# Turning K with VectorE's block transposes and SBUF-to-SBUF copies instead of TensorE transposes

## The chip, the cores and the metric

One core of a Trainium2 chip runs the whole program in one launch. The metric is device time in microseconds (us). The kernel before takes 240.83 us, the median of 3 runs (240.41 to 241.09). TensorE is called PE, ScalarE ACT, VectorE DVE, GpSimd POOL, and SyncE, which issues most DMAs, SP.

## The reference, cut to what matters

A small Perceiver decoder of two layers works on `x`, 2 x 32 latent tokens of width 512, in float32. The change concerns the cross attention of layer 1, whose keys and values come from `ctx_4096`, 2 x 512 tokens:

```python
x = x + _L0_xattn_ref(_layernorm(x), ctx_4096, ...)     # quantised product
x = x + _L0_attn_ref(_layernorm(x), ...)                # 32 heads of 16
x = x + _L0_ffn_ref(_layernorm(x), ...)                 # router, 16 experts, shared expert
x = x + _L1_xattn_ref(_layernorm(x), ctx_4096, ...)     # below
x = x + _L1_attn_ref(_layernorm(x), ...)
x = x + _L1_ffn_ref(_layernorm(x), ...)

def _L1_xattn_ref(hidden_states, cross_attention_states, attention_mask, Wq, Wk, Wv, Wo, q_norm_w, k_norm_w):
    q = (hidden_states @ Wq.T).reshape(bsz, q_len, H, HD).transpose(0, 2, 1, 3)              # H = 32, HD = 128
    k = (cross_attention_states @ Wk.T).reshape(bsz, kv_len, KVH, HD).transpose(0, 2, 1, 3)  # KVH = 8
    v = (cross_attention_states @ Wv.T).reshape(bsz, kv_len, KVH, HD).transpose(0, 2, 1, 3)
    q, k = _rmsnorm(q, q_norm_w), _rmsnorm(k, k_norm_w)     # k, v repeated 4 times
    scores = jnp.einsum('bhqd,bhkd->bhqk', q, k) * scale + attention_mask
    probs = jax.nn.softmax(scores, axis=-1)
    out = jnp.einsum('bhqk,bhkd->bhqd', probs, v)
    return out.transpose(0, 2, 1, 3).reshape(bsz, q_len, H * HD) @ Wo.T
```

## The kernel before

K and V of the 1024 context tokens depend on nothing that the latents go through, so their products are cut up and put wherever PE would otherwise wait in layer 0. There are 32 units, each one context tile (128 tokens) by 512 columns of K or V: units 0 to 7 make half of V, units 8 to 23 are the 16 key units (two weight parts of 8 tiles), units 24 to 31 make the other half of V. A unit has four quarters of three matmuls, because float32 operands are split into a high and a low part. `FILL` says how many of the 128 quarters stand at each named place of the program; `rest` is the long run of them ahead of layer 1's attention, with nothing else to do on PE. A unit uses PSUM bank 0 or 1 in turn, so that unit u waits until unit u-2 has been copied out.

A key unit goes through five engines' hands. ACT copies it from PSUM to one of three buffers `kn` (L1124) and takes its square sums per head (L1132). POOL raises them to -1/2 (L1327, L1331). DVE scales the four heads (L770). PE turns it with four transposes through PSUM bank 2 (L375), and ACT copies the result to `kT` (L1115). `turned(n)` in `fill` places these transposes.

Each engine works strictly in the order in which its program is written, and that order sets what stands behind what: `evac(name)` is the share of ACT, DVE or POOL in the quarters of a place. `split(i)` (L1148 on ACT, L780 on DVE) makes the high and low parts of piece i of the weights. Pieces 14, 15 belong to the second K part, 16, 17 to the second V part. SP loads layer weights as 34 items of 1 MB through a ring of 5 slots; item i waits until item i-5 has been used.

Of the kernel before, what the change touches and what calls it, by code (L numbers as in the profile page):

```python
# [18 lines left out]
BF16 = mybir.dt.bfloat16  # L19
# [4 lines left out]
P = 128  # L24
# [26 lines left out]
SLOT = 2048  # L51
# [9 lines left out]
FILL = [("start", 4), ("start2", 4), ("start3", 6), ("quant", 4), ("quant2", 10), ("mix", 7), ("mix2", 1), ("ln1", 1), ("heads", 3), ("soft1", 6), ("pv1", 3),  # L61
        ("ln2", 9), ("ln2b", 1), ("route", 0), ("ffn1", 2), ("ffn2", 0), ("ffn3", 3), ("ffn4", 2), ("ln3", 5), ("ln3b", 1), ("q0", 5), ("rest", 47), ("last", 4)]


WARM = [("first", 33), ("norm4", 5), ("turn4", 3), ("soft2", 9), ("pv2", 1), ("lo", 3), ("move", 2), ("norm5", 5), ("turn5", 3), ("rank", 2)]
# [3 lines left out]
K_FIRST = TILES  # L69
FILL_TO = {}  # L70
# [18 lines left out]
kv_unit_done kraw_ready kms_ready kms_eps rk_ready kn_ready kT_psum kT_ready v_ready  # L89
# [7 lines left out]
def build(nc, x_d, cst_d, fb_d, rw_d, ctx_d, kv_d, items_d, mask_d, late_d, ag_d, l1w_d, out_d):  # L97
    with ExitStack() as ctx:
# [45 lines left out]
        ACT_SPLIT_AFTER = {4: (13,), 18: (16,), 21: (17,)}  # L144
        DVE_SPLIT_AFTER = {14: (14, 15), 18: (16,), 21: (17,)}
# [8 lines left out]
        o7 = o5 + SLOT + L_N  # L154
        last_w = [lw[:, o:o + WIDE].rearrange("p (a n) -> p a n", n=HALF) for o in (o7, o4)]
# [82 lines left out]
        def turned(n):  # L238

            return key_of(n // 4 - 3) if n % 4 == 1 else None  # L240
# [31 lines left out]
        def _(sp):  # L272
# [42 lines left out]
            load_raw(16)  # L315
            load_raw(17)
# [24 lines left out]
        def _(pe):  # L341
            def fill(name):
# [4 lines left out]
                for n in range(n0, n1):  # L347
# [16 lines left out]
                    chi, clo = (v[:, 512 * kc + P * c:512 * kc + P * c + P] for v in hi_lo["c", b])  # L364
# [279 lines left out]
            for k in range(NU + 3):  # L644
                if k < NU:
# [3 lines left out]
                    elif k:  # L649
                        pe.wait_ge(s["v_ready"], KUNITS - 2 + k)  # L650
# [800 lines left out]
```

## Time and profile before

| what | value |
|---|---|
| median of 3 runs | 240.83 us |
| profiled execution | 242.2 us |
| span of the profile | 240.3 us |
| PE busy | 230.8 us (96%) |
| DVE, ACT busy | 112.7 us (47%), 114.6 us (48%) |
| POOL busy | 29.5 us (12%) |
| DMA | 52.86 MB, mean 220 GB/s |

The span is what the traced instructions cover; the profiled execution took 1.9 us more than that, and 1.4 us more than the median. PE's busy share counts matmuls that overlap in its pipeline, so the chain of waits is read beside it. The DMA engines run near 420 GB/s while items are streamed in (about 72 to 125 us) and are idle in most of `rest`.

### The profile page before, as it was taken

The page shows a single profiled execution, that of the slowest core. Times are in us where ns is not written, and L with a number is a line of the kernel's source. Part 1 is how long each engine was busy: PE and PEld are TensorE (multiplying, and loading weights), DVE is VectorE, ACT ScalarE, POOL GpSimd, SP SyncE. Part 2 cuts the span into 40 slices and gives each one's busy share as a digit, 9 for nine tenths or more (in the row PEclk, how much of TensorE's full clock was granted, in tenths as well). Part 3 has the DMA queues.
Part 4 walks back from the last instruction along what each step waited for, and adds up shares of the span by engine and source line. Part 5 has one row for each costly group of instructions (what it writes and reads, how often), then busy time and mean ns, then how long its engine had stood idle before and what let it go on. Part 6 is the DMA issues. An engine that isn't in the chain of part 4 may idle for free.

```text
span 240.3 us, 4424 instructions
## 1 busy us (share of the span) xinstructions
PE 230.8 (96%) x1725; PEld 156.1 (65%) x1725; DVE 112.7 (47%) x331; ACT 114.6 (48%) x320; POOL 29.5 (12%) x49
## 2 busy tenths in 40 slices
PE   5999999999999999999898999999999999999993
PEld 5878767778544465733486888875776767755551
DVE  1989816635496320624242420015562726066862
ACT  4579243745751241534389853135566566401210
POOL 1000011233202020331222330000000000000000
PEclk9999999999999999999999999999999999999999
DMA  6999948918798999989990001005999000013000
GB/s 210 363 399 421 419 179 274 382 49 344 262 338 326 426 428 419 423 271 386 420 390 8 0 4 44 0 0 174 390 422 380 40 0 0 3 38 140 5 3 22
DMA packets 12357, 52.86 MB, mean 220 GB/s; under 512 B 1264, under 2 KB 4720, under 8 KB 7344
## 3 DMA queue, kind: packets, MB, share of 16 engines
q1 hardware_dynamic: 11824, 51.72, 56.4%
q10 hardware_dynamic: 512, 0.85, 1.0%
q8 instruction: 14, 0.23, 0.4%
q14 instruction: 7, 0.06, 0.1%
HBM read 52.44 MB, written 0.13 MB: 219 GB/s over the span
## 4 chain that ended last, share of the span: by engine, by line
PE 82%; DMA 9%; DVE 3%; ACT 3%; issue 2%; DVEq 0%; ACTq 0%
PE ps L366 35%; DMA ring<-in_items 7%; PE ps L670 6%; PE ps L651 6%; PE ps L627 5%; PE ps L418 4%; PE ps L518 4%; PE ps L606 3%; PE ps L568 3%; PE ps L661 3%; PE ps L375 3%; PE ps L395 2%; DMA kT<-in_kv 2%; PE ps L640 2%; PE ps L727 1%
## 5 line engine op out<-in xcount | busy, mean ns | idle before, releaser
L366 PE MATMUL ps<-wsp,cts 128*128 128x512 f32 x372 | 93.2, 400 | 0.0
L366 PEld LDWEIGHTS ps<-wsp,cts 128*128 128x128 f32 x372 | 67.8, 188 | 16.4 <-issue 2.1
L1013 DVE CUSTOM_DVE_ANT_0 r<-ps,kn 128x512 f32<-128x512 f32 x16 | 11.1, 691 | 29.2 <-PE ps L651 29.2
L770 DVE TENSOR_SCALAR kn<-kn,sc 128x128 f32<-128x128 f32 x64 | 13.9, 281 | 13.7 <-POOL sc L1331 13.7
L1280 ACT ACTIVATE r<-r,sc 128x512 f32<-128x512 f32 x16 | 11.6, 724 | 16.1 <-DVE sc L1013 16.1
L1132 ACT ACTIVATE ksq<-kn 128x128 f32<-128x128 f32 x64 | 19.0, 298 | 0.5
L1137 ACT ACTIVATE V<-ps 128x512 f32<-128x512 f32 x16 | 9.3, 594 | 16.6 <-PE ps L366 16.6
L670 PE MATMUL ps<-r,V 128*128 128x128 f32 x128 | 17.0, 277 | 0.1
L1331 POOL TENSOR_TENSOR sc<-sc 128x4 f32<-128x4 f32 x16 | 16.6, 1038 | 1.3
L651 PE MATMUL ps<-kT,r 128*128 128x512 f32 x32 | 16.5, 603 | 0.0
L670 PEld LDWEIGHTS ps<-r,V 128*128 128x128 f32 x128 | 15.5, 192 | 0.5 <-ACT r L1289 0.5
L518 PE MATMUL ps<-ring,xT 128*64 128x512 f32 x64 | 14.8, 598 | 0.7 <-DMA ring<-in_items 0.7
L606 PE MATMUL ps<-ring,xT 128*64 128x512 f32 x64 | 14.6, 599 | 0.7 <-DMA ring<-in_items 0.7
L1124 ACT ACTIVATE kn<-ps 128x512 f32<-128x512 f32 x16 | 9.5, 595 | 10.5 <-PE ps L366 10.5
L661 PEld LDWEIGHTS ps<-cst,r 128*128 128x128 f32 x64 | 7.8, 141 | 8.8 <-issue 4.6
L1115 ACT ACTIVATE kT<-ps 128x512 f32<-128x512 f32 x16 | 9.4, 587 | 7.0 <-PE ps L375 7.0
L1357 POOL TENSOR_TENSOR sc<-sc 128x1 f32<-128x1 f32 x2 | 1.1, 554 | 89.5 <-DVE sc L812 89.5
L1132 ACT ACTIVATION_READ_ACCUMULATOR ksq<-kn 128x1 f32 x64 | 12.0, 187 | 0.0
L1327 POOL TENSOR_SCALAR sc<-sc 128x4 f32<-128x4 f32 x16 | 4.2, 264 | 61.1 <-ACT ksq L1132 60.2
L627 PE MATMUL ps<-ring,lastw 128*64 128x256 f32 x96 | 11.0, 383 | 0.0
L375 PE MATMUL ps<-cst,kn 128*128 128x128 f32 x64 | 9.6, 273 | 0.7 <-ACT kT L1115 0.7
L1289 ACT ACTIVATE r<-ps 128x512 f32<-128x512 f32 x16 | 9.3, 579 | 2.2 <-PE ps L661 2.1
(227 smaller groups left out, 297.3 us busy)
## 6 DMA issues: line engine op xcount, KB each, us to landing
ring<-in_items SPq DMA_DIRECT2D x32, 1024.0 KB, 9.0
lastw<-in_l1w SPq DMA_DIRECT2D x5, 1024.0 KB, 11.9
kT<-in_kv SPq DMA_DIRECT2D x9, 256.0 KB, 7.1
V<-in_ctx SPq DMA_DIRECT2D x2, 1024.0 KB, 9.9
kT<-in_kv SPq DMA_DIRECT2D x4, 512.0 KB, 10.5
lastw<-in_items SPq DMA_DIRECT2D x2, 1024.0 KB, 7.5
r<-in_fb SPq DMA_DIRECT2D x1, 1408.0 KB, 5.8
V<-in_kv SPq DMA_DIRECT2D x2, 512.0 KB, 9.8
```

The source lines that it names most:

```text
L366: mm = pe.matmul(unit_bank(u), a, w, start=(kc == 0 and q == 0), stop=(kc == KC - 1 and q == 2))
L375: mm = pe.transpose(ps[:, 2, P * j:P * j + P], kn[:, ki % 3, P * j:P * j + P], ident)
L518: mm = pe.matmul(ps[T * h:T * h + T, n, :], xT[:, 2 * a + k, :], w[:, k, h, :], start=(a == 0 and k == 0), stop=(a == 1 and k == 1))
L606: mm = pe.matmul(ps[T * h:T * h + T, (3, 4, 6, 7)[m], :], xT[:, 2 * a + k, :], w[:, k, h, :], start=(a == 0 and k == 0), stop=(a == 1 and ...
L627: mm = pe.matmul(halves(7)[h], otx[:, GH * g + j, :], w[:, j, 256 * h:256 * h + 256], start=(g == 0 and j == 0), stop=(g == KVH - 3 and j ...
L651: pe.matmul(bank(SBANKS[k % 3]), qTx[:, g, b, :], kT[:, g, b, :], start=True, stop=True).then_inc(s["sx_done"], 1)
L661: mm = pe.transpose(ps[:, (2, 5)[u % 2], P * j:P * j + P], pb[u % 3][:, P * j:P * j + P], ident)
L670: mm = pe.matmul(ps[:, 3 + u % 2, 0:P], V[:, g // 4, 4 * b + j, HD * (g % 4):HD * (g % 4) + HD], ptb[u % 2][:, P * j:P * j + P], start=(j ...
L770: ins = dve.tensor_scalar(cols, cols, rk[v % 2][:, g:g + 1], None, ALU.mult)
L1132: ins = act.activation(ksq[:, head], kn[:, k % 3, head], ACT.Square, scale=float(HD ** -0.5), accum_out=kms[k % 2][:, g:g + 1])
L1280: act.activation(pb[u % 3], pb[u % 3], ACT.Exp, bias=pmx[:, u:u + 1], scale=-1.0, accum_out=psm[:, u:u + 1]).then_inc(s["pexp_done"], 1)
L1331: pool.tensor_tensor(rk[k % 2], kms[k % 2], nhalf, ALU.pow).then_inc(s["rk_ready"], 1)
```

## The change

Line numbers of the kernel after are those of the second listing of order rows. The transposes of key units leave PE, and the copy to `kT` leaves ACT. The columns of a context tile are taken four apart (`(m c) -> c m`), so that unit c of a batch holds tokens c, c+4, c+8 and so on. DVE, having scaled a unit, turns it in blocks of 32 x 32 into `k_blocks`, four areas of 1 MB that are free by then: two quarters of `kT`'s own space, half of the second V buffer, and slot 0 of the item ring. When four units are turned, SP issues 16 copies from SBUF to SBUF (`move_keys`), each 32 partitions x 4 heads x 128 tokens, that is 128 runs of 512 bytes. The first scores of a quarter wait for its copies.

```diff
-        ("heads", 3), ("soft1", 6), ("pv1", 3), ("ln2", 9), ... ("rest", 47), ("last", 4)]
+        ("heads", 3), ("soft1", 7), ("pv1", 3), ("ln2", 10), ... ("rest", 45), ("last", 4)]
-WARM = [("first", 33), ...
+WARM = [("first", 101), ...
-            warm("first", 7, kn[:, 0, 0:256].bitcast(BF16), 140)
+            warm("first", 7, kn[:, 0, 0:256].bitcast(BF16), 44)
...
-        ACT_SPLIT_AFTER = {4: (13,), 18: (16,), 21: (17,)}
-        DVE_SPLIT_AFTER = {14: (14, 15), 18: (16,), 21: (17,)}
+        ACT_SPLIT_AFTER = {4: (13,), 17: (16,), 18: (17,)}
+        DVE_SPLIT_AFTER = {18: (16,), 19: (17,)}
...
+        k_blocks = (kraw[:, 3 * SLOT:], kraw[:, 2 * SLOT:3 * SLOT], vraw[:, 0:SLOT], ring[:, 0, :])
...
+            def move_keys(m):                                    # SP
+                sp.wait_ge(s["k_turned"], 4 * m + 4 - MOVED)
+                if m == 2:
+                    sp.wait_ge(s["k_in0"], 16 * MOVES)
+                    sp.wait_ge(s["k_in1"], 16 * MOVES)
+                g, b = 4 * (m // 2), m % 2
+                for i in range(4):
+                    src = k_blocks[m][S * i:S * i + S, :].rearrange("p (g j n) -> p j g n", g=4, j=4)
+                    for j in range(4):
+                        sp.dma_start(kT[S * j:S * j + S, g:g + 4, b, P * i:P * i + P], src[:, j])\
+                          .then_inc(s[f"k_in{m}"], 16)
...
-            for i in range(9, ITEMS - 8 + SLOTS):
-                load_item(i)
-            sp.wait_ge(s["kT_psum"], KUNITS)
+            move_keys(0)
+            for i in range(9, I_XO):
+                load_item(i)
+            move_keys(1)
+            move_keys(2)
+            for i in range(I_XO, ITEMS - 9 + SLOTS):
+                load_item(i)
+            move_keys(3)
+            sp.wait_ge(s["k_in3"], 16 * MOVES)
+            load_item(ITEMS - 9 + SLOTS)
...
-                    chi, clo = (v[:, 512 * kc + P * c:512 * kc + P * c + P] for v in hi_lo["c", b])
+                    chi, clo = (v[:, 512 * kc:512 * kc + 512] for v in hi_lo["c", b])
+                    if moved(u):
+                        chi, clo = (v.rearrange("p (m c) -> p c m", c=4)[:, c] for v in (chi, clo))
...
-                        for j in range(4):                       # PE, in fill
-                            mm = pe.transpose(ps[:, 2, P * j:P * j + P], kn[:, ki % 3, P * j:P * j + P], ident)
-                        mm.then_inc(s["kT_psum"], 1)
...
+                    if g % 4 == 0:                               # PE, ahead of a score
+                        pe.wait_ge(s[f"k_in{2 * (g // 4) + b}"], 16 * MOVES)
...
+                        if moved(u - 1):                         # DVE, behind the four scalings
+                            dve.wait_ge(s["kn_ready"], v + 1)
+                            if v == 12:
+                                dve.wait_ge(s["item_used"], I_XO)
+                            dve.transpose(k_blocks[v // 4].rearrange("p (m r c) -> p c m r", c=4, r=S)[:, v % 4],
+                                          kn[:, v % 3, :].rearrange("p (m r) -> p m r", r=S)).then_inc(s["k_turned"], 1)
...
+            split(14)                                            # DVE: ahead of evac("soft1"); ACT: ahead of evac("heads")
+            split(15)
...
-                        act.activation(kT[:, g:g + 4, b, P * c:P * c + P],
-                                       bank(2).rearrange("p (g n) -> p g n", g=4), ACT.Copy).then_inc(s["kT_ready"], 1)
...
+                        if v == 8:                               # ACT, copy of unit 24 to V
+                            act.wait_ge(s["k_in2"], 16 * MOVES)
```

The loads of pieces 14 to 17, which stood between items 6 and 9, stand ahead of item 4.

On ACT, from the self-attention of layer 0 to its feed-forward part. Before (L1194 fills `vbd`, L1124 and L1132 are a key unit, L1199 is the softmax's exponential, L1153 the copy of the turned latents `xT` that the router waits for):

```order
L1194 ACTIVATE r<-ps 32x16x16 x4
L1124 ACTIVATE kn<-ps 128x512
L1132 ACTIVATE ksq,sc<-kn 128x128 x4
L1199 ACTIVATE ps<-ps 128x512
...
L1124 ACTIVATE kn<-ps 128x512
L1132 ACTIVATE ksq,sc<-kn 128x128 x4
L1115 ACTIVATE kT<-ps 128x4x128
L1153 ACTIVATE xT<-ps 128x256
L1209 ACTIVATE sc<-sc 128x16
L1148 ACTIVATE wsp<-kT 128x1024 x2
```

After (L1215, L1143, L1151, L1222, L1174, L1169 are the same lines, in that order L1194, L1124, L1132, L1199, L1153, L1148):

```order
L1215 ACTIVATE r<-ps 32x16x16 x4
L1169 ACTIVATE wsp<-kT 128x1024 x2
L1143 ACTIVATE kn<-ps 128x512
L1151 ACTIVATE ksq,sc<-kn 128x128 x4
L1222 ACTIVATE ps<-ps 128x512
...
L1143 ACTIVATE kn<-ps 128x512
L1151 ACTIVATE ksq,sc<-kn 128x128 x4
L1174 ACTIVATE xT<-ps 128x256
L1232 ACTIVATE sc<-sc 128x16
```

The two splits moved ahead of a key unit and the exponential. The key unit ahead of the `xT` copy is unit 14 now; it was unit 13 before, and unit 14 came behind that copy. At the next such place, ahead of layer 1's queries, ACT reads before and after:

```order
L1233 ACTIVATE r<-ps 16x64
L1124 ACTIVATE kn<-ps 128x512
L1132 ACTIVATE ksq,sc<-kn 128x128 x4
L1115 ACTIVATE kT<-ps 128x4x128
L1153 ACTIVATE xT<-ps 128x256
```

```order
L1254 ACTIVATE r<-ps 16x64
L1143 ACTIVATE kn<-ps 128x512
L1151 ACTIVATE ksq,sc<-kn 128x128 x4
L1169 ACTIVATE wsp<-V 128x1024
L1174 ACTIVATE xT<-ps 128x256
```

Unit 17 stands there instead of unit 16, and the split of piece 16 came with it. On SP's queue, from the first items to the mask, before and after:

```order
L278 DMA ring<-in_items 128x2048 x3
L288 DMA kT<-in_kv 128x1024 x2
L278 DMA ring<-in_items 128x2048
L314 DMA r<-in_fb 128x2816
L278 DMA ring<-in_items 128x2048
L288 DMA V<-in_kv 128x1024 x2
L278 DMA ring<-in_items 128x2048 x22
L321 DMA kn<-in_mask 32x512 x4
```

```order
L291 DMA kT<-in_kv 128x1024 x2
L291 DMA V<-in_kv 128x1024 x2
L281 DMA ring<-in_items 128x2048 x4
L329 DMA r<-in_fb 128x2816
L281 DMA ring<-in_items 128x2048
L304 DMA kT<-kT 32x4x128 x16
L281 DMA ring<-in_items 128x2048 x17
L304 DMA kT<-kT 32x4x128 x16
L304 DMA kT<-V 32x4x128 x16
L281 DMA ring<-in_items 128x2048 x4
L304 DMA kT<-ring 32x4x128 x16
L281 DMA ring<-in_items 128x2048
```

The first 16 copies stand ahead of item 9, the next 32 behind item 25, the last 16 ahead of item 30 and the mask.

## Rows read from the trace of the kernel before

**Rows 1.** Page, engines' busy time and the chain by engine
```profile
PE 230.8 (96%) x1725; PEld 156.1 (65%) x1725; DVE 112.7 (47%) x331; ACT 114.6 (48%) x320; POOL 29.5 (12%) x49
...
PE 82%; DMA 9%; DVE 3%; ACT 3%; issue 2%; DVEq 0%; ACTq 0%
```

**Rows 2.** Chain of waits, 40 to 64 us: start us, us, what
```profile
43.24 4.33 PE ps L366 x18
47.57 0.44 PE ps L375 x4
...
53.51 0.90 PE ps L366 x3
...
61.23 0.40 PE ps L404 x4
61.63 0.90 PE ps L366 x3
```

**Rows 3.** Chain of waits, 94 to 160 us
```profile
96.21 2.95 PE ps L366 x12
...
101.56 0.57 PE ps L606
...
131.31 2.77 PE ps L366 x12
...
159.55 0.86 PE ps L651 x2
```

**Rows 4.** Groups of instructions: count | busy us, mean ns | idle before
```profile
L375 PE MATMUL ps<-cst,kn 128*128 128x128 f32 x64 | 9.6, 273 | 0.7 <-ACT kT L1115 0.7
L1042 DVE STREAM_TRANSPOSE r<-r 128x512 f32<-128x512 f32 x2 | 2.1, 1056 | 0.1
L894 DVE STREAM_TRANSPOSE r<-r 128x512 f32<-128x512 f32 x1 | 0.7, 711 | 0.0
```

**Rows 5.** ACT in order of time, 40 to 68 us: start us, us
```profile
42.28 0.60 ACT L1124 ACTIVATE kn<-ps 128x512 f32<-128x512 f32 x1 [0.24 <-PE ps L366]
...
44.00 0.19 ACT L1132 ACTIVATION_READ_ACCUMULATOR ksq<-kn 128x1 f32 x1
44.77 0.58 ACT L1199 ACTIVATE ps<-ps 128x512 f32<-128x512 f32 x1 [0.58 <-DVE ps L888]
...
61.77 0.38 ACT L1153 ACTIVATE xT<-ps 128x256 f32<-128x256 f32 x1
...
63.87 1.99 ACT L1148 ACTIVATE wsp<-kT 128x1024 fp32r<-128x1024 f32 x2
```

**Rows 6.** DVE in order of time, 47 to 57 us
```profile
47.12 0.71 DVE L894 STREAM_TRANSPOSE r<-r 128x512 f32<-128x512 f32 x1
...
56.66 0.86 DVE L770 TENSOR_SCALAR kn<-kn,sc 128x128 f32<-128x128 f32 x4
```

**Rows 7.** ACT and POOL around the start of `rest`
```profile
125.38 1.28 ACT L1256 ACT_TABLE_LOAD   x1
...
124.09 1.04 POOL L1331 TENSOR_TENSOR sc<-sc 128x4 f32<-128x4 f32 x1
```

**Rows 8.** SP's issues in order of time; DMA issues with KB and us to landing
```profile
147.31 1.73 SPq L321 DMA_DIRECT2D kn<-in_mask  x4
...
164.57 2.48 SPq L327 DMA_DIRECT2D lastw<-in_l1w  x3
...
kn<-in_mask SPq DMA_DIRECT2D x4, 64.0 KB, 1.9
```

**Rows 9.** PE in order of time, first products and waits for items
```profile
1.19 3.56 PE L395 MATMUL ps<-kn 128*128 128x140 bf16 x33 [1.19 <-DVE kn L827]
6.03 1.20 PE L384 MATMUL ps<-wsp,cts 128*128 128x512 f32 x4 [1.29 <-ACT wsp L1148]
...
37.83 1.96 PE L470 MATMUL ps<-ring,xT 128*32 128x128 f32 x64
...
116.00 1.94 PE L606 MATMUL ps<-ring,xT 128*64 128x512 f32 x8 [0.72 <-DMA ring<-in_items]
```

More of the change, by code:

```diff
@@ L57 @@
 ITEMS = 34
-FILL = [("start", 4), ("start2", 4), ("start3", 6), ("quant", 4), ("quant2", 10), ("mix", 7), ("mix2", 1), ("ln1", 1), ("heads", 3), ("soft1", 6), ("pv1", 3),
-        ("ln2", 9), ("ln2b", 1), ("route", 0), ("ffn1", 2), ("ffn2", 0), ("ffn3", 3), ("ffn4", 2), ("ln3", 5), ("ln3b", 1), ("q0", 5), ("rest", 47), ("last", 4)]
-WARM = [("first", 33), ("norm4", 5), ("turn4", 3), ("soft2", 9), ("pv2", 1), ("lo", 3), ("move", 2), ("norm5", 5), ("turn5", 3), ("rank", 2)]
+FILL = [("start", 4), ("start2", 4), ("start3", 6), ("quant", 4), ("quant2", 10), ("mix", 7), ("mix2", 1), ("ln1", 1), ("heads", 3), ("soft1", 7), ("pv1", 3),
+        ("ln2", 10), ("ln2b", 1), ("route", 0), ("ffn1", 2), ("ffn2", 0), ("ffn3", 3), ("ffn4", 2), ("ln3", 5), ("ln3b", 1), ("q0", 5), ("rest", 45), ("last", 4)]
+WARM = [("first", 101), ("norm4", 5), ("turn4", 3), ("soft2", 9), ("pv2", 1), ("lo", 3), ("move", 2), ("norm5", 5), ("turn5", 3), ("rank", 2)]
 UNITS, TILES = 32, 8
@@ L69 @@
 K_FIRST = TILES
+MOVES = 16
+MOVED = 0
 FILL_TO = {}
@@ L236, in value_of, with moved @@
             return None if key_of(u) is not None else u if u < K_FIRST else u - KUNITS
-        def turned(n):
-            return key_of(n // 4 - 3) if n % 4 == 1 else None
+        def moved(u):
+            return key_of(u) is not None and key_of(u) >= MOVED
         def quarter(n):
@@ L305, in _ @@
             sp.dma_start(rw_t[:, :], rw_d).then_inc(s["rw_in"], 16)
+            for i in range(14, 18):
+                load_raw(i)
             for i in range(4, 9):
                 load_item(i)
-                if i == 6:
-                    load_raw(14)
-                    load_raw(15)
                 if i == 7:
@@ L363, in fill @@
                     hi, lo = (v[:, 512 * kc:512 * kc + 512] for v in hi_lo["w", part])
-                    chi, clo = (v[:, 512 * kc + P * c:512 * kc + P * c + P] for v in hi_lo["c", b])
+                    chi, clo = (v[:, 512 * kc:512 * kc + 512] for v in hi_lo["c", b])
+                    if moved(u):
+                        chi, clo = (v.rearrange("p (m c) -> p c m", c=4)[:, c] for v in (chi, clo))
+                    else:
+                        chi, clo = (v[:, P * c:P * c + P] for v in (chi, clo))
                     for q, (a, w) in enumerate(((chi, hi), (chi, lo), (clo, hi))):
@@ L616, in _ @@
             NU = KVH * B
-            pe.wait_ge(s["kT_ready"], KUNITS)
             pe.wait_ge(s["qTx_ready"], 8)
@@ L1196, in _ @@
                    .then_inc(s["vbd_ready"], 1)
+            split(14)
+            split(15)
             evac("heads")
@@ L1209, in _ @@
             act.activation(re, lg, ACT.Exp, bias=rz[:, 0:1], accum_out=rz[:, 1:2]).then_inc(s["re_done"], 1)
-            split(14)
-            split(15)
             def copy_hT(n, dst, w):
```

15 lines of the change are left out of this document (2 added, 13 removed).

## The prediction

> **What bounds the kernel now.** I read the page first: PE is busy for 96% of the span and stands for 82% of the chain that ended last [rows 1]. So what leaves PE is worth its own length, where nothing else is late in its place. The chain in order of time gives that length: each turn of a key unit is one piece of four transposes, 0.44 us, between two runs of products [rows 2]. Its spacing in the long run `rest` confirms it: 2.77 us for the 12 products of a unit, so 0.69 for a quarter and 0.23 for one product [rows 3]. The groups say how many there are: 64 transposes, hence 16 turns, and that PE once waited 0.7 us for ACT's copy to `kT` [rows 4]. Then I read ACT, DVE and SP in order of time around each place where the change puts something new ahead of work that PE waits for, since an engine that is busy for half of the span can still be late at one point.
>
> The sum is made on the profiled execution, 242.2 us with a span of 240.3. The median of the runs shown, 240.83, lies 1.4 us below it; a difference found on the one is taken over to the other.
>
> **What goes.** 16 turns x 0.44 = 7.04 us of PE. The wait for ACT's `kT` copy, 0.74 us (0.7 in the row), goes too, since that copy (16 of them on ACT) is gone [rows 4]. Together 7.8 us. The quarters of `FILL` only move: soft1 and ln2 get one more each, `rest` two fewer.
>
> **What comes, place by place.** *Softmax of layer 0.* The exponential started at 44.77, when DVE's shift was done; ACT had been free for 0.58 us. Now two splits stand ahead of the key unit in front of it. ACT is free at 42.28 - 0.24 = 42.04; the splits take 1.99, the key unit from 42.28 to 44.19, 1.91 [rows 5]. 42.04 + 1.99 + 1.91 = 45.94, so the exponential is 1.17 late. DVE's block transpose behind it ended at 47.12 + 0.71 = 47.83 [rows 6] and ends at 49.00 now. PE reached the probabilities' product at 47.57, before the turn; one more quarter makes it 43.24 + 4.33 + 0.69 = 48.26 [rows 2]. PE waits 0.8 us.
>
> *Router.* PE is 1.05 us behind the old trace here (49.05 for 48.00), so `ln2` begins at 54.56 for 53.51. It took 61.23 - 53.51 = 7.72 us with three turns and nine quarters [rows 2]; without the turns (1.31) and with a tenth quarter (0.69) it takes 7.10 and ends at 61.66. That tenth quarter ends unit 14, whose copy and squares now precede ACT's `xT` copy: 61.66 + 1.91 + 0.39 = 63.96. In the old order ACT could copy at 61.77 [rows 5]. PE has its own turn (0.40) and one quarter (0.90) to do, until 62.96. It waits 1.0 us and reaches the router 1.5 us later than before.
>
> DVE has more in this stretch: splits 14 and 15, four scalings (0.86) [rows 6] and a block transpose for each unit. No row shows this transpose. The one that writes contiguously takes 711 ns, the one whose innermost writes are scattered 1056 [rows 4]; ours scatters too (every fourth element), so I take 1.06 us. From 49.00, two splits (I take ACT's 2.0) and two units of 0.86 + 1.06 end at 54.8; layer norm took 56.66 - 53.51 = 3.15 [rows 2, 6], so its result stands at 58.0, over 3 us ahead of PE's 61.66; even 2 us a transpose would stay covered. 16 x 1.06 = 17 us on DVE cost nothing elsewhere, as PE's four products of a unit last 2.77 against 0.86 + 1.06.
>
> *Layer 1's queries.* PE loses two turns between the router and the end of the feed-forward: 96.21 + 1.5 - 0.88 = 96.8. Unit 17 ends four quarters later, 2.95 on, at 99.8 [rows 3]. ACT then has a key unit (1.91), a split (1.0) and the `xT` copy (0.39): 103.1. PE needs only five quarters, its turn and one quarter: 96.8 + 3.64 + 0.39 + 0.90 = 101.75. It waits 1.4 us, and the query products start near 103.15 instead of 101.56.
>
> *The copies.* Their issue is the nearest to the mask's: four DMAs of 32 partitions in 1.73 us, start to start 0.46, landing 1.9 us after issue [rows 8]. 16 take 7.4 us of SP. The first 16 start when key 3 is turned, near 60, and hold up item 9 by two or three us; PE wants it only behind the five items that are loaded already, and I put nothing there. The next 16 follow item 25. The third set needs 12 turned units. Unit 19 ends near 124.8 (the query products end at 116.00 + 1.94 [rows 9], 1.6 later); ACT is behind until its table load (1.28) [rows 7], at about 126.9. Then 1.91 on ACT, 1.3 on POOL (its power 1.04 [rows 7]), 0.86 + 1.06 on DVE: turned at 132.0, the last copy issued at 138.9, landed at 140.8. ACT's copy of unit 24 waits for it, ends at 141.4, and PE wants that bank at 141.5. This is met by a hair, so I put 0.3 us there; its other end is 3.3 us, if each issue takes the 0.67 or more that some rows of SP show (three loads in 2.48 us, mean 0.83) [rows 8]. The last 16 copies delay item 30 and the mask to about 155 us, when `rest` ends; the mask's first result is wanted some 3 us later.
>
> *The warm-up.* 101 x 44 columns are 4444, for 4620 before in 3.56 us, and 1.29 us of idle time follow [rows 9]. If each matmul cost what one did then (0.108), 101 would take 10.9 us and hold PE up by 6. But 64 matmuls of 128 columns with a weight load each took 1.96 us, 0.03 each [rows 9]; I take 3.4 to 4.5 us, and nothing.
>
> **The sum.** -7.8 + 0.8 + 1.0 + 1.4 + 0.3 = -4.3 us. PE's wait of 0.72 for item 25 [rows 9] I leave. 242.2 - 4.3 = 237.9 for a profiled execution, 240.83 - 4.3 = 236.5 for the median.
>
> **The weight loads.** The 16 key units have 192 products, and their stationary operand is now read four elements apart. The row of the turns bounds a contiguous load: four transposes, each with its own 128 columns to load, take 0.44, so at most 0.11 us a load [rows 2]. A product takes 0.23. A load may double and still hide behind the product before it. DVE's scattered write is 1.49 times its contiguous one [rows 4]; by that ratio a load takes 0.16, hidden. I take nothing. The Trainium skill speaks against this edit: by Advanced Engine Details and Errata, section Memory Cachelines, an access pattern wants at least two hits on each 16-byte line of SBUF to run at full speed, and a step of four float32 gives one. Were a load to take twice as long by that rule, 0.22 us, the sum would still be -4.3; whether it is so, no row of before shows.
>
> **The rivals.** *First, no new wait forms*, because ACT and SP run ahead of these times: the whole 7.8 us, 233.0. For it: most of the waits above are near 1 us, differences of long sums. Against it: the order on ACT is fixed, and 1.91 + 0.39 behind unit 14 is read from rows.
>
> *Second, slower: the copies are late.* Place: ACT's copy of unit 24, and behind it item 30 and the mask. The wait at unit 24 grows by 16 times what a copy takes beyond 0.46. At 0.73 us a copy the wait is 16 x 0.27 = 4.3 and the gain is gone; from there the kernel is slower. At 1 us a copy it is 8.6: 245.1. For it: runs of 512 bytes occur nowhere in the trace, and SP's issues reach 0.83 in one group. Against it: the mask's issues. Between 0.46 and 0.73 lies a smaller gain, about 239.
>
> *Third, slower: the weight loads show.* They must exceed 0.23 us. At three times their length, 0.33, each product loses 0.10: 192 x 0.10 = 19, 255.7. Against it: the ratio of 1.49.
>
> *Fourth, the warm-up is bound by count*: +6 - 4.3, 242.5.
>
> **How the numbers follow.** Forecast (gain 3 to 6 us): 0.58. First rival: 0.12. Smaller gain by late copies, 1 to 3 us: 0.10. Second rival, slower: 0.09. Third: 0.06. Fourth: 0.03. A sum near zero: 0.02. About 0.3%, 0.7 us, is what a measurement of this kernel can tell. So faster 0.79, same 0.05, slower 0.16. The range leaves out half of the first rival and the slower cases: 233.8 to 240.6.
>
> **What would show it.** In the profile after: no transposes of `kn` on PE; PE idle ahead of L505 (probabilities) about 0.8 us, of L522 (router) 1.0 with ACT's `xT` copy L1174 as releaser, of L622 (queries) 1.4, by the same; block transposes L793 of about 1.06 us; SP's L304 in runs of 7 to 8 us; products L390 still 0.23 apart in key units. The forecast is wrong if the key units' products are spaced wider, if ACT idles for `k_in2` by more than 1 us, or if these waits are not there.

## The result, and the profile after

The kernel after takes 252.24 us (median of 4 runs, 252.07 to 252.63), the kernel before, run beside it, 240.96 (240.41 to 241.92). The ratio is 1.0467, with a 95% interval of 1.0423 to 1.0511. It is 11.3 us slower, where 4.3 us less were forecast; the range (233.8 to 240.6) does not hold it.

The page of after, its busy times, its rows of TensorE and of the granted clock in 40 slices, and the chain that ended last; [rows 1] has the same of before.

```profile
PE 231.8 (93%) x1729; PEld 164.0 (66%) x1729; DVE 130.1 (52%) x347; ACT 106.0 (42%) x304; POOL 30.5 (12%) x49
...
PE   6999999999897999989999959993999999999994
...
PEclk9999999999999999999999997998899999999998
...
PE 60%; DMA 12%; SPq 10%; ACT 6%; DVE 5%; issue 4%; POOL 1%; ACTq 0%; DVEq 0%; POOLq 0%
PE ps L390 17%; SPq L304 9%; DMA ring<-in_items 8%; PE ps L687 6%; PE ps L668 6%; PE ps L642 4%; PE ps L434 4%; PE ps L534 4%; PE ps L622 3%; PE ps L584 3%; PE ps L678 3%; PE ps L411 2%; DMA kn<-in_mask 2%; DMA kT<-in_kv 2%; ACT ksq L1151 1%
```

TensorE's share of the chain fell from 82% to 60%, and SP's sequencer, which had none, now has 10%, nearly all of it the copies of L304 (9%). Two slices of TensorE stand out, a 5 and a 3, and behind each the clock is low. What TensorE waited for (engine, line, releaser: total, times, longest):

```profile
PE ps L668 <- ACT V L1158: 4.3, 1, 4.3
PE ps L390 <- ACT V L1158: 2.8, 1, 2.8
PE ps L534 <- DMA ring<-in_items: 1.9, 3, 0.9
...
PE ps L622 <- ACT xT L1174: 1.1, 1, 1.1
...
PE ps L522 <- ACT xT L1174: 0.8, 1, 0.8
PE ps L622 <- DMA ring<-in_items: 0.5, 1, 0.5
...
PE ps L505 <- DVE r L917: 0.4, 1, 0.4
```

The waits of 1.1, 0.8 and 0.4 are those the prediction placed at the queries, the router and the probabilities. The waits of 4.3 and 2.8 it did not place or took for 0.3 us. Waits for items (L534 and L622 on `ring<-in_items`) come to 2.4 us; before, they came to 1.4, half of it in [rows 9] and half here:

```profile
PE ps L518 <- DMA ring<-in_items: 0.7, 2, 0.5
```

SP's queue shows where they come from (start, duration of a run of issues, count):

```profile
61.64 11.12 SPq L304 DMA_DIRECT2D kT<-kT  x16
72.80 1.56 SPq L281 DMA_DIRECT2D ring<-in_items  x3
...
136.36 10.25 SPq L304 DMA_DIRECT2D kT<-V  x16
146.65 2.25 SPq L281 DMA_DIRECT2D ring<-in_items  x4
148.94 13.50 SPq L304 DMA_DIRECT2D kT<-ring  x16
164.26 0.33 SPq L281 DMA_DIRECT2D ring<-in_items  x1
164.64 1.82 SPq L341 DMA_DIRECT2D kn<-in_mask  x4
```

16 copies take 10.25 us, one each 0.64, not the 0.46 of the mask's [rows 8]. ACT waits for the landing of the third 16 and only then copies unit 24, for whose bank TensorE waits:

```profile
148.12 1.09 ACT L1158 ACTIVATE V<-ps 128x512 f32<-128x512 f32 x2 [5.69 <-DMA kT<-V]
```

The last 16 take 13.5, and the mask starts at 164.64. The issues by kind (KB each, median us from issue to landing) say why the last ones are worse:

```profile
kT<-V SPq DMA_DIRECT2D x16, 64.0 KB, 2.0
...
kT<-ring SPq DMA_DIRECT2D x16, 64.0 KB, 8.3
...
kn<-in_mask SPq DMA_DIRECT2D x4, 64.0 KB, 4.6
```

Alone a copy lands 2.0 us after its issue; behind items 26 to 29, four loads of 1 MB, it takes 8.3. The chain in order of time (start, length, piece) from the last copy to TensorE:

```profile
161.84 2.41 DMA kT<-ring
...
164.64 0.43 SPq L341
...
166.04 4.47 DMA kn<-in_mask
...
170.53 0.44 DVE kn L1021
...
170.99 0.69 DVE r L1038
...
171.73 0.81 ACT r L1301 x2
172.54 0.49 ACT V L1158
...
173.08 1.75 PE ps L668 x2
```

The last copy lands at 164.24; only then SP issues item 30 and the mask. DVE needs the mask for the first softmax, and on ACT the last unit's copy to V stands behind that softmax's exponential. Behind both long waits TensorE is slow (window, length, busy time and instructions by engine, granted clock, DMA share, GB/s):

```profile
144.00:148.00 4.00, 1.92 (x9) 1.26 (x7) 1.86 (x5) 0.00 (x0) 0.00 (x0) 1.00 0.48 107
...
150.00:152.00 2.00, 2.00 (x6) 1.61 (x5) 0.00 (x0) 0.00 (x0) 0.00 (x0) 0.50 1.00 418
152.00:154.00 2.00, 2.00 (x8) 1.55 (x8) 0.00 (x0) 0.59 (x1) 0.00 (x0) 0.76 1.02 430
...
174.00:176.00 2.00, 2.00 (x6) 1.19 (x6) 1.09 (x4) 0.40 (x1) 0.00 (x0) 0.50 1.13 364
```

A clock of 0.50 is 1.2 GHz, and six products stand where there are ten or eleven at 1.00. By the windows from 148 to 154, 2 x (0.11 + 0.50 + 0.24) = 1.7 us are lost behind the first wait; by those from 172 to 180 (0.86, 0.50, then 0.89 for 4 us) again 1.7 behind the second.

Where TensorE stands at the same work, in us from the start, with the later run that repairs the order (value units swapped):

| TensorE starts | before | after | swapped |
|---|---|---|---|
| last four first products | 7.97 | 9.50 | 7.70 |
| probabilities' product | 47.93 | 50.70 | 49.48 |
| router | 62.46 | 66.07 | 64.86 |
| queries | 101.49 | 107.44 | 104.23 |
| first scores | 159.39 | 164.11 | 155.71 |
| third scores | 165.92 | 175.48 | 162.24 |
| last product | 236.35 | 246.36 | 233.92 |

### The profile page after: what moved, and what is told of

Read it like the earlier page. It is cut to its first block, busy times and chain, and to the rows that moved or that the text cites. A ratio compares the mean times of both kernels' runs of the same rounds, so it can differ in the third digit from the quotient of the medians.

```text
span 250.3 us, 4488 instructions
## 1 busy us (share of the span) xinstructions
PE 231.8 (93%) x1729; PEld 164.0 (66%) x1729; DVE 130.1 (52%) x347; ACT 106.0 (42%) x304; POOL 30.5 (12%) x49
## 4 chain that ended last, share of the span: by engine, by line
PE 60%; DMA 12%; SPq 10%; ACT 6%; DVE 5%; issue 4%; POOL 1%; ACTq 0%; DVEq 0%; POOLq 0%
PE ps L390 17%; SPq L304 9%; DMA ring<-in_items 8%; PE ps L687 6%; PE ps L668 6%; PE ps L642 4%; PE ps L434 4%; PE ps L534 4%; PE ps L622 3%; PE ps L584 3%; PE ps L678 3%; PE ps L411 2%; DMA kn<-in_mask 2%; DMA kT<-in_kv 2%; ACT ksq L1151 1%
## 5 line engine op out<-in xcount | busy, mean ns | idle before, releaser
L390 PE MATMUL ps<-wsp,cts 128*128 128x512 f32 x372 | 94.2, 409 | 2.8 <-ACT V L1158 2.8
L390 PEld LDWEIGHTS ps<-wsp,cts 128*128 128x128 f32 x372 | 80.8, 255 | 13.8 <-ACT V L1158 3.7
L668 PE MATMUL ps<-kT,r 128*128 128x512 f32 x32 | 18.0, 647 | 4.3 <-ACT V L1158 4.3
L1151 ACT ACTIVATE ksq<-kn 128x128 f32<-128x128 f32 x64 | 19.0, 298 | 0.5
L1158 ACT ACTIVATE V<-ps 128x512 f32<-128x512 f32 x16 | 9.2, 593 | 23.8 <-PE ps L390 18.1
L1352 POOL TENSOR_TENSOR sc<-sc 128x4 f32<-128x4 f32 x16 | 17.7, 1109 | 1.3
L534 PE MATMUL ps<-ring,xT 128*64 128x512 f32 x64 | 15.0, 601 | 1.9 <-DMA ring<-in_items 1.9
L622 PE MATMUL ps<-ring,xT 128*64 128x512 f32 x64 | 14.6, 598 | 1.6 <-ACT xT L1174 1.1
L1143 ACT ACTIVATE kn<-ps 128x512 f32<-128x512 f32 x16 | 9.5, 596 | 14.0 <-PE ps L390 13.9
L1151 ACT ACTIVATION_READ_ACCUMULATOR ksq<-kn 128x1 f32 x64 | 11.9, 186 | 0.0
L622 PEld LDWEIGHTS ps<-ring,xT 128*64 128x64 f32 x64 | 4.2, 136 | 10.0 <-issue 7.2
L534 PEld LDWEIGHTS ps<-ring,xT 128*64 128x64 f32 x64 | 4.2, 136 | 10.0 <-issue 5.9
```

Source lines behind the costliest of these rows:

```text
L390: mm = pe.matmul(unit_bank(u), a, w, start=(kc == 0 and q == 0), stop=(kc == KC - 1 and q == 2))
L534: mm = pe.matmul(ps[T * h:T * h + T, n, :], xT[:, 2 * a + k, :], w[:, k, h, :], start=(a == 0 and k == 0), stop=(a == 1 and k == 1))
L622: mm = pe.matmul(ps[T * h:T * h + T, (3, 4, 6, 7)[m], :], xT[:, 2 * a + k, :], w[:, k, h, :], start=(a == 0 and k == 0), stop=(a == 1 and ...
L668: pe.matmul(bank(SBANKS[k % 3]), qTx[:, g, b, :], kT[:, g, b, :], start=True, stop=True).then_inc(s["sx_done"], 1)
L1151: ins = act.activation(ksq[:, head], kn[:, k % 3, head], ACT.Square, scale=float(HD ** -0.5), accum_out=kms[k % 2][:, g:g + 1])
L1352: pool.tensor_tensor(rk[k % 2], kms[k % 2], nhalf, ALU.pow).then_inc(s["rk_ready"], 1)
```

## The experiments

The medians are of 4 or 10 runs. The ratio is to the kernel before, run beside each, which had 240.9 to 241.4 us.

| run | median us | ratio | 95% interval |
|---|---|---|---|
| warm-up as before | 252.14 | 1.0455 | 1.0388 to 1.0523 |
| stride only (on before) | 243.98 | 1.0105 | 1.0039 to 1.0171 |
| quarter of the copies | 239.03 | 0.9901 | 0.9864 to 0.9938 |
| short copies | 249.15 | 1.0327 | 1.0268 to 1.0386 |
| mask first | 246.16 | 1.0178 | 1.0101 to 1.0256 |
| first move later | 249.86 | 1.0377 | 1.0323 to 1.0431 |
| busy while waiting | 252.98 | 1.0484 | 1.0447 to 1.0522 |
| short warm-up only (on before) | 242.44 | 1.0069 | 1.0036 to 1.0102 |
| five moves | 255.08 | 1.0572 | 1.0523 to 1.0621 |
| sixteen reordered | 246.70 | 1.0207 | 1.0142 to 1.0272 |
| five reordered | 247.70 | 1.0256 | 1.0188 to 1.0324 |
| five, old FILL | 247.02 | 1.0249 | 1.0188 to 1.0311 |
| value units swapped | 239.77 | 0.9952 | 0.9917 to 0.9987 |
| swapped, old FILL | 237.98 | 0.9865 | 0.9823 to 0.9906 |
| swapped, no stride | 237.40 | 0.9876 | 0.9802 to 0.9949 |
| only values swapped | 252.66 | 1.0468 | 1.0392 to 1.0544 |
| eight fewer | 238.66 | 0.9899 | 0.9861 to 0.9938 |
| eight more | 239.76 | 0.9925 | 0.9885 to 0.9965 |

**Is it SP's copies?** A quarter of them:

```diff
-MOVES = 16
+MOVES = 4
-                    for j in range(4):
+                    for j in range(1):
                         sp.dma_start(kT[S * j:S * j + S, ...
```

> The kernel after with 4 of the 16 copies in each of the four moves (those into the first 32 partitions; the rest of kT keeps what the buffer held before). Theory: what is lost is lost to SP, which issues 16 copies in 10.3 us and keeps items, mask and the copy of unit 24 waiting: with 2.6 us a move the waits of 2.85 us (unit 24) and 4.32 us (mask) and the delay of about 1.9 us at the layer-0 feed-forward go, 252.2 - 9 = 243 us. Rival: the loss is on TensorE and ScalarE themselves (weight loads, warm-up, order of splits): 249 us or more.

Here twelve of the 16 copies are left out, so `kT` is not filled; the work of TensorE is the same. It gained 13.2 us, 4 more than I had summed; 3.4 of these are the low clock behind the two waits, which I left out. None of the waits on SP's account is left. So the copies cost more than the whole loss. Then copies of a quarter of the size:

```diff
-  sp.dma_start(kT[S*j:S*j+S, g:g + 4, b, P*i:P*i+P], src[:, j])
+  sp.dma_start(kT[S*j:S*j+S, g:g + 1, b, P*i:P*i+P], src[:, j, 0:1])
```

> The kernel after with all 16 copies in each move, each a quarter as large (one key head, 32 runs of 512 bytes in place of 128; the rest of kT keeps what the buffer held before). If an issue costs the same whatever it carries, copies stay 0.64 us apart and the time stays within 1 us of 252.2. Rival: the spacing of 0.64 us comes from the number of runs, or from the DMA engines being full: then the copies come 0.3 us or less apart and the time falls to that of the run with a quarter of the copies, some 243 to 246 us.

Here is their first move in SP's queue:

```profile
62.20 10.90 SPq L304 DMA_DIRECT2D kT<-kT  x16
```

16 short copies take SP 10.9 us, whole ones 11.1, so the price of these is per issue. Behind items 26 to 29 size does count: the last 16 take 10.1 us short and 13.5 whole. The time lay 3 us below 252.2, not within 1. In the trace 1.7 us of that are the clock: TensorE waits 2.4 us for unit 24, in place of 2.85, and the granted clock behind that wait stays at 1.00.

**Which wait costs what?** The mask ahead of the last move:

```diff
-            move_keys(3)
-            sp.wait_ge(s["k_in3"], 16 * MOVES)
-            load_item(ITEMS - 9 + SLOTS)
+            sp.wait_ge(s["k_turned"], KUNITS)
             for g in range(4):
                 sp.dma_start(nmask[S * g:S * g + S, :], mask_d)
+            move_keys(3)
+            sp.wait_ge(s["k_in3"], 16 * MOVES)
+            load_item(ITEMS - 9 + SLOTS)
```

> The kernel after with the four mask loads ahead of the last 16 copies (they wait only until all 16 keys are turned), not behind them and item 30. In the trace of after TensorE waits 4.32 us for what follows the mask, and the granted clock is 0.68 and 0.89 in the 8 us behind that wait, which costs about 1.7 us more. Theory (SP's order is at fault, and the clock follows the wait): both go, 252.2 - 6.0 = 246.2 us. Rival 1: the dip of the clock comes by itself: 247.9 us. Rival 2: another thing is as late as the mask (item 30, or the last keys for the scores): 250 us or more.

246.16: wait and low clock both went, as expected. From the first scores to the last product it takes 76.98 us, as before (76.96), where after took 82.25, so the two are worth 5.3 us. Part of the rest is luck: in the profiled execution the first products ran at full clock, 1.9 us earlier than in after. The first move behind item 25:

```diff
-            move_keys(0)
             for i in range(9, I_XO):
                 load_item(i)
+            move_keys(0)
             move_keys(1)
```

> The kernel after with the first 16 copies behind item 25, ahead of the second 16, so that item 9 is issued 8 us earlier. Theory: the three waits for items in the layer-0 feed-forward and the queries (1.9 and 0.5 us by the trace of after, 2.1 more than without most copies) go: 252.2 - 2.1 = 250.1 us. Rival: they are due to the ring's bandwidth and not to the copies ahead of item 9, or the gain is given back at unit 24, whose wait is unchanged in absolute time: 252 us.

249.86: the waits of 1.9 us at the expert weights are gone. Item 9 was issued at 68.59, so the copies had held it up by 4.2 us of the 7.9 by which it was late. Unit 24 is waited for 3.9 us in place of 2.85, the mask 3.3 in place of 4.3. Behind that wait of 3.3 the clock did not fall:

```profile
172.00:174.00 2.00, 2.00 (x8) 0.88 (x7) 0.98 (x4) 0.75 (x3) 0.00 (x0) 1.00 1.10 352
```

Next, TensorE kept busy ahead of unit 26's products, where it waits for unit 24's bank:

```diff
+                    if kc == 0 and u == 26:
+                        for _ in range(10):
+                            pe.matmul(bank(2), cst[:, 0:64].bitcast(BF16),
+                                      cst[:, 0:256].bitcast(BF16), ...)
```

> The kernel after, and while TensorE waits for ACT's copy of unit 24 it does ten matmuls without use (128x512, bf16, some 2.2 us), into a bank that nothing reads. The wait of 2.85 us stays as it is; the granted clock behind it was 0.69 for 4 us and 0.88 for 4 more. Theory: the clock falls because TensorE stood idle; kept busy, it keeps 1.0, and 1.7 us come back: 250.5 us. Rival: the fall comes from the load of the DMA engines or from what ran earlier: no change, 252.2 us, and a clock of 0.7 to 0.9 behind the wait as before.

The window behind that wait, and TensorE's longest wait:

```profile
150.00:152.00 2.00, 2.00 (x10) 1.65 (x10) 0.00 (x0) 0.60 (x1) 0.00 (x0) 1.00 1.01 422
```

```profile
PE ps L671 <- ACT V L1161: 6.0, 1, 6.0
```

The clock stayed at 1.00 where after has 0.50, with the same DMA load (422 GB/s): the fall comes from TensorE's own idleness. By the Trainium skill, TensorE: Matmul & The Clock Gate, section HAM oscillation, a wait for a transfer lets the clock fall and the work behind it starts slow; the trace agrees, with 0.50 behind the 2.85 us of waiting in after. It does not follow every such wait: behind 3.3 us in the run before and 3.5 in the run with five moves the clock stayed at 1.00. The time did not move all the same: the first scores came 2.5 us earlier (0.9 of it from a faster start), the wait for the mask grew from 4.3 to 6.0, and the clock behind it was low for longer (0.50 and 0.74 in the windows from 172 to 180), which cost 2.9 us in place of 1.7. The mask is SP's, and SP does not run faster when TensorE does. To take unit 24's wait away itself, the last eight value units change their order of context tiles:

```diff
-                    part, tile = u // TILES, u % TILES
+                    part, tile = u // TILES, (u + 4 * (u >= 24)) % TILES
...
-                        if v == 8:
+                        if v == 12:
...
-  V[:, v // TILES, v % TILES, :]
+  V[:, v // TILES, (v + 4 * (v >= 8)) % TILES, :]
```

> The kernel after with only the last eight value units' order of tiles changed. Theory: the wait of 2.85 us at unit 24 and the 1.7 us of low clock behind it go, but SP issues the mask no earlier, so TensorE waits that much longer for it: 251.5 to 253 us, as when TensorE was kept busy during that wait. Rival: the two waits are apart and each is worth its length: 247.7 us.

252.66, no gain; its wait for the mask and two windows:

```profile
PE ps L668 <- ACT V L1158: 8.9, 1, 8.9
```

```profile
164.00:168.00 4.00, 0.00 (x0) 0.00 (x0) 0.00 (x0) 0.00 (x0) 0.00 (x0) 0.63 0.95 336
168.00:172.00 4.00, 0.87 (x1) 0.50 (x2) 2.39 (x7) 2.00 (x5) 0.00 (x0) 0.50 1.09 343
```

Two waits in a row whose releasers stand in one queue are not two costs: the second takes back what the first gives.

**Can the issues be fewer?** Each move by way of DRAM:

```diff
+                far = scratch[m].rearrange("(j s) (g i n) -> i s g j n", ...)
                 for i in range(4):
-                    for j in range(4):
-                        sp.dma_start(kT[S * j:S * j + S, ...], src[:, j])
+                    sp.dma_start(far[i], src).then_inc(s["k_out"], 16)
+                sp.wait_ge(s["k_out"], 64 * (m + 1))
+                sp.dma_start(kT[:, g:g + 4, b, :], scratch[m]...)
```

> The kernel after with each move of 256 KB made in 5 DMAs in place of 16: four write the turned block to a buffer in DRAM (each 32 partitions, runs of 512 bytes, their places permuted), and behind their landing one reads it back into kT with 128 partitions and runs of 2 KB. Nothing else changes. Copies a quarter as large stood as far apart (0.64 us) as whole ones, so I hold the number of issues for the cost. Theory: a move holds SP for 5 x 0.64 + 2 = 5.2 us, not 10.3; unit 24 and the mask are waited for 2 to 4 us less each and the clock does not fall: 241 to 244 us. Rival: it is bytes and runs that count (twice as many bytes are moved now): no better than 250 us.

It is slower, 255.08. SP's queue at the first move, and two kinds of issue:

```profile
62.00 3.87 SPq L305 DMA_DIRECT2D scratch<-kT  x4
70.00 0.58 SPq L307 DMA_DIRECT2D kT<-scratch  x1
```

```profile
kT<-scratch SPq DMA_DIRECT2D x4, 1024.0 KB, 5.5
...
scratch<-V SPq DMA_DIRECT2D x4, 256.0 KB, 4.1
```

A move carries 1 MB (not the 256 KB that I wrote, which is a quarter of it). A write of 256 KB lands 4.1 us after its issue and the read of 1 MB 5.5 after its own, so the first move lands 13.5 us after its first issue, with 16 copies 12.6. I had taken 2 us for the wait between. Fewer issues, no shorter move. The theory fell; what counts here is when a move has landed.

**What is left when the order is repaired?** First move later, mask first and the old warm-up together, with 16 copies and with five:

> The kernel after with its 16 direct copies a move, and three edits together: the first move behind item 25, the mask loads ahead of the last move, the warm-up of 33 x 140. Left of the loss is the wait for unit 24 (3.9 us in the run with the first move later) and the 1.7 us of low clock behind it. Theory: 252.2 - 6.0 (mask) - 2.1 (items) - 1.5 (warm-up) = 242.6, and up to 1 us above that as unit 24's wait takes some of the earlier start back: 242.6 to 243.8 us, still slower than before. Rival: the edits' gains do not add, 246 us.

> The same three edits with five DMAs a move. Then no wait of SP's making should be left but at most 1 us at unit 24: the run with a quarter of the copies had 239.0 us with the short warm-up, so 239.0 - 1.5 = 237.5 us, 237 to 238.5. Rival: the landings of two DMAs in a row (over 4 us) keep unit 24 waiting by 2 us or more and the clock falls again: 241 us.

246.7 and 247.7, above both expectations. In the traces only unit 24's wait is left of SP's making, 4.9 and 6.3 us: it grew as the edits brought TensorE's work forward. The clock behind it is low for longer, too: with 16 copies it costs 2.9 us, where the sum had 1.7. Near the end 1.6 and 1.1 us more are lost, of which below. With the FILL of before:

> As the run before it, with FILL as in the kernel before (soft1 6, ln2 9, rest 47). ACT then has no key unit ahead of the router's xT copy, and the one ahead of the exponential of layer 0 comes without a wait of TensorE behind it. Theory: TensorE's waits of 0.37 us (probabilities) and 0.85 us (router) go, 1.2 us faster than with the new FILL: 236.3 us. Rival: the two quarters filled these gaps, and the waits come back as longer ones at the same places: no difference.

No difference can be measured (the intervals overlap): the router's wait is gone, but the probabilities' grew from 0.4 to 1.1, and TensorE still waits 5.8 us for unit 24, which SP releases. Then the swap of the value units on top of the sixteen reordered, with the mask also ahead of items 26 to 29:

> The 16 direct copies a move, with the three edits of the run with 16 copies reordered, and two more: the last eight value units take their context tiles in the order 4 to 7, 0 to 3, so that ACT writes over the third turned block at unit 28 and not at unit 24 (11 us later); and the mask stands ahead of items 26 to 29. Theory: the last wait of SP's making (4.9 us, and 1.7 us of low clock behind it) goes: 246.7 - 6.6 = 240.1 us by the medians, 237.5 by the trace (first scores 3.54 us later than before, less 6.9). So 237.5 to 240.1 us, faster than before for the first time. Rival: another wait takes its place (the mask, the last keys, item 30) and the time stays above 241.

239.77, the first below before with all copies made. TensorE's longest waits behind the start:

```profile
PE ps L623 <- ACT xT L1175: 1.1, 1, 1.1
PE ps L737 <- issue: 0.9, 1, 0.9
PE ps L523 <- ACT xT L1175: 0.8, 1, 0.8
```

The swap that was worth nothing alone is worth 6.9 us here, with the mask's new place. On it, the FILL of before (soft1 6, ln2 9, rest 47):

> The run before it with FILL as in the kernel before. With five moves the old FILL brought the queries 2.4 us forward for 1.4 us of filling moved behind them, and unit 24's wait swallowed it. Theory: nothing swallows it now, 1 to 1.5 us faster than the run before it. Rival: no difference.

237.98, the fastest in which nothing is left out or changed: 1.35% less than before (0.94 to 1.77). The old FILL is worth 1.8 us by the medians, 1.6 by the trace. And the stride taken away:

```diff
-  chi, clo = (v.rearrange("p (m c) -> p c m", c=4)[:, c] for v in ...)
+  chi, clo = (v[:, P * c:P * c + P] for v in (chi, clo))
```

> The run with the value units swapped, with the stationary operand of the key units read contiguously (the context rows of K come out in another order within each tile; the work is the same). The products of key units stood 0.235 us apart strided, 0.227 contiguous: 192 x 0.009 = 1.7 us. Theory: 1.7 us faster than with the stride. Rival: as in the kernel before with the stride alone, 3.1 us (there the turns stood between the products).

2.4 us faster than with it. The stride alone, put on the kernel before:

> The kernel before, in which only the stationary operand of the 16 key units is read four elements apart (the rows of K come out in another order within each tile, so the scores are of permuted contexts; the amount of work is that of before). Theory: each of the 192 products is some 5 to 10 ns later, because the longer weight load is not wholly hidden: 1.1 us slower than before, about 242.0 us. Rival 1, the prediction's term: hidden, 240.9 us. Rival 2: the wider load is the main cause of the loss of 11 us: 245 us or more.

3.1 us slower (the interval allows 0.9 to 4.1), nearly three times what the theory gave and below rival 2. Weight loads between 125 and 142 us (count, busy, mean ns), of stride only, then of swapped without stride:

```profile
L370 PEld LDWEIGHTS ps<-wsp,cts 128*128 128x128 f32 x59 | 14.1, 307 | 0.1
```

```profile
L391 PEld LDWEIGHTS ps<-wsp,cts 128*128 128x128 f32 x76 | 14.2, 188 | 3.1
```

A strided load takes 307 ns on the mean of that window, a contiguous one 188; contiguous products stand 227 ns apart. With strided loads and no turns they stand 231 to 240 ns apart, 0.235 on the mean: 192 x 0.0085 = 1.6 us of the 2.4; where the rest goes was not settled. So a load can last longer than the spacing and cost only 8 ns of it: 59 loads of 307 ns are 18.1 us in 14.1 busy ones, that is, they overlap each other. In stride only, a unit with its turn takes 3.38 us in `rest` and 3.19 before; 16 x 0.19 = 3.0, the whole loss, of which about half is the spacing and the rest stands at the turns. By the Trainium skill, Advanced Engine Details and Errata, section Memory Cachelines, fewer than two hits on a 16-byte line of SBUF cost speed. The traces agree, at a factor of 1.6 in the load and 1.04 in the spacing.

**The warm-up.** The warm-up as before on the kernel after, and 101 x 44 columns on the kernel before:

```diff
-WARM = [("first", 101), ...
+WARM = [("first", 33), ...
-            warm("first", 7, kn[:, 0, 0:256].bitcast(BF16), 44)
+            warm("first", 7, kn[:, 0, 0:256].bitcast(BF16), 140)
```

> The kernel after, with the 33 warm-up matmuls of 140 columns of the kernel before in place of 101 of 44. In the trace of after the warm-up's matmuls stand 0.037 us apart to their end and the first eight real products 0.43, and the first quarter of filling starts 1.60 us later than before. Theory: the short matmuls leave TensorE at its lower clock for the first products, so this run is 1.6 us faster than after, about 250.6 us. Rival: the first products are late because their splits are, whatever the warm-up is: no change, 252.2 us.

> The kernel before, in which only the warm-up is 101 matmuls of 44 columns in place of 33 of 140. Theory: the first real products run at half the clock, as in the trace of after, and everything behind them is 1.6 us later: 242.5 us. Rival: what is late at the start is made up at a later wait (the undoing of this edit alone brought the start forward by 1.6 us and the time by 0.1 with a spread of 1 us): 240.9 to 241.3 us.

Short warm-up only cost 1.2 us by the medians, 1.7 by the profiled execution. Its first products:

```profile
1.18 3.88 PE L395 MATMUL ps<-kn 128*128 128x44 bf16 x101 [1.18 <-DVE kn L827]
5.67 2.07 PE L384 MATMUL ps<-wsp,cts 128*128 128x512 f32 x4 [0.60 <-ACT wsp L1148]
```

Four first products took 1.20 us before [rows 9] and take 2.07 here, at 1.2 GHz, and the last of them start 1.28 us later. But the first scores are only 0.4 late: the waits for items between shrink from 1.4 to 0.5 us, which is the rival's case. The rest of the loss is a stop near the end:

```profile
228.15 0.44 PE L719 MATMUL ps<-r,cst 32*32 32x64 f32 x18
229.62 0.43 PE L719 MATMUL ps<-r,cst 32*32 32x64 f32 x14 [1.03 <-issue]
```

So this run does not show that the slow start costs 1.2 us. The slow start does not come in every execution: of nine profiled executions with 101 x 44, six were slow at this place and three (mask first, busy while waiting, only values swapped) were not; of nine with 33 x 140, one was slow and one partly. Taking the short warm-up back from the kernel after gave 0.1 us, though its trace starts 1.6 earlier. Part is the mask again (its wait grew from 4.3 to 4.8); ahead of the same small group TensorE is 1.1 us early, and there this run, too, loses that much:

```profile
236.65 0.47 PE L736 MATMUL ps<-r,cst 32*32 32x64 f32 x28
237.82 0.39 PE L736 MATMUL ps<-r,cst 32*32 32x64 f32 x4 [0.71 <-issue]
```

Nothing is waited for. Seven profiled kernels with 33 warm-up matmuls and no turns have this stop, all after 28 of the 32. Before and after, with 64 and 68 more matmuls ahead of it, have none; short warm-up only, with 132 more, has the one above, after 18 of the 32 and so 122 matmuls further on in the stream. With 25 x 186 and 41 x 113 columns in the warm-up, on swapped with the old FILL:

> The run with swapped value units and the old FILL, its warm-up of 25 matmuls of 186 columns in place of 33 of 140 (4650 columns for 4620). Theory: the stop belongs to a place in TensorE's instruction stream, so it now falls eight instructions later in the program, behind the group of 32 small matmuls, among matmuls of 512 and 257 columns that last 0.12 us and more and may hide it: 0 to 0.9 us faster than 238.0. Rival: it belongs to that group itself: it stays after 28 of the 32, 238.0 us.

> The same with 41 matmuls of 113 columns (4633). Theory: the stop falls eight instructions earlier in the program, after 20 of the 32, with the same length: 238.0 us. Rival: it stays after 28.

The timeline of eight more:

```profile
226.10 0.44 PE L737 MATMUL ps<-r,cst 32*32 32x64 f32 x20
227.29 0.42 PE L737 MATMUL ps<-r,cst 32*32 32x64 f32 x12 [0.75 <-issue]
```

The stop moved eight matmuls forward, to 20 of 32. With eight fewer the group runs through, and the 16 matmuls behind it take 2.61 us where they took 1.96: moved again, not hidden. So such a stop belongs to a place in TensorE's stream of instructions, and not to the group. There is more than one such place, and with 64 or 68 more matmuls none shows. In both runs the first products were slow, so 238.66 and 239.76 are no gain on 237.98. The traces hold one hint at the cause: in the nine kernels where the stop shows as idle time, it ends 1.3 to 1.6 us after the end of a 16 KB packet of the page's DMA kind "instruction", and the longest packet (1.39 us) goes with the longest stop (1.26). The kernels without a stop have such packets as well, so that the loading of instructions makes it is not shown.

## Why the prediction was wrong, point by point

Two of the signs that the prediction named for its failure are in the profile: the key units' products stand wider apart (0.235 us for 0.227), and ACT idles for `k_in2`, the landing of the third 16 copies (5.69 us).

*The turns*: right. They were worth a little more: with a turn the units of `rest` stood 3.19 apart, without it and with contiguous loads 12 x 0.227 = 2.72, so 0.47 for a turn, not 0.44.

*The three places on ACT*: right in place and releaser, a little less in size. From the start's offset on, the probabilities came 0.94 us later (1.0 forecast), but only 0.4 of it was waiting (0.8); the waits at router and queries were 0.85 and 1.10 (1.0 and 1.4). DVE's transposes took 1.08 to 1.16 us (1.06) and cost nothing. In swapped without stride, where only these terms are left, the first scores come 5.9 us earlier than before, not 4.6: the turns give 0.5 more, and the waits for items, which the prediction left as they were, shrink from 1.4 to 0.5.

*The copies*: this step failed, in three terms.
- "Their issue is the nearest to the mask's", 0.46: measured 0.64. The mask comes from DRAM and the copies from SBUF; that this is the reason was not tried; size is not, as the short copies show. The prediction had the rule that prices it: at 0.64 the wait at unit 24 is 0.3 + 16 x 0.18 = 3.2 us, and 2.85 was measured. By the same rule the sum would still be a gain of 1.4, the outcome that I gave 0.10; that the kernel became slower came of the next two terms and of the clock.
- "I put nothing there", for item 9: it was issued at 72.80 in place of 64.90, 4.2 us of that by the copies, and the waits for items grew from 1.4 to 2.4 us (three of 1.9 together, and 0.5 at the queries). Without most copies there are 0.2.
- "The mask's first result is wanted some 3 us later": I let SP be done at 155. It began the last move at 148.94, behind items 26 to 29, needed 13.5 us for it, waited for its landing and issued the mask at 164.64. This was the largest: third scores against first scores 4.84 us later than in before, and the chain behind it (softmax, exponential, last V copy) was not in the working. With the clock behind it and what before waits there taken off it is 5.3 us, by the run with the mask first.

*The clock*: the working had no term for it, which is a step that failed as well. Each of the two long waits cost 1.7 us more in the stretch behind it.

*The warm-up*: "I take 3.4 to 4.5 us, and nothing". It took 3.9, right, but left the clock at 1.2 GHz for the first products. In after that is 1.6 us at the start and 1.1 ahead of the stop's place; on the kernel before only 0.4 of it reached the first scores.

*The weight loads*: "hidden". 2.4 to 3.1 us. The bound was read from the turns' spacing (0.11 a load), whereas the products' own loads last 188 ns, and strided 307, more than the 227 of a product. The third rival would have made 80 ns a product of that; it was 8, since the loads overlap.

With these sizes, the forecast's -4.3 kept: -4.3 + 1.0 (items) + 2.55 (unit 24, less the 0.3 already there) + 1.7 (clock behind it) + 5.3 (mask and clock) + 1.1 (warm-up) + 2.4 (loads) = 9.75, against 10.0 in the traces and 11.3 by the medians. The terms touch one another, as the experiments show, so more than a rough agreement is not to be read from it.

## What to carry to other kernels

Price a DMA by its issue on its own queue, taken from both ends of the rows, and then follow everything queued behind it to who wants it; where the last thing in a queue ends a wait, repairing an earlier wait gives nothing until the last is repaired, and the same edit may then be worth 7 us. A long wait of TensorE can cost more than its length: of the 16 waits of over 2 us in these traces, 13 had a low clock behind them, which took 1.6 to 3.0 us more, and three (2.4, 3.3 and 3.5 us) had not. Judge an idea after its order is repaired: this change lost 11.3 us as it stood and gains 3.3 with the same copies, their order repaired, and the FILL and the warm-up of before. And compare two kernels place by place before a difference of 1 us is given to an edit: a stop elsewhere may have made it.

## What the runs showed of the hardware

- An issue from SP cost 0.64 us for a copy within SBUF, of 64 KB or of 16 KB, and 0.46 for a mask load of 64 KB from DRAM.
- Strided weight loads (every fourth float32) lasted 307 ns in place of 188, and the products stood 235 ns apart in place of 227.
- Copies behind four loads of 1 MB landed 8.3 us after issue, alone 2.0.
- 256 KB written to DRAM landed after 4.1 us, 1 MB read back in 5.5.
- After 2.85 and 4.3 us of idle time TensorE's granted clock was 0.50 for 2 us and more; with 8.9 us of idle time, 0.63, 0.50 and 0.59 in three windows of 4 us. Behind waits of 2.4, 3.3 and 3.5 us (short copies, first move later, five moves) it was 1.00. Matmuls without use during the wait of 2.85 kept it at 1.00.
- Stops of 0.7 to 1.3 us, with nothing waited for, moved through the program as matmuls were added or taken away ahead of them; two stood 122 matmuls apart in the stream. The cause stays open.
